# Attention and feed-forward block: z in the two halves of one PSUM bank, two output projections of four in score banks, projections ahead of z on TensorE, V projected in slots 3 and 6 with two staging buffers

## The diff under test

z of pair `pr` goes to half `pr % 2` of `zp`. Of a head's four output projections the middle two go to the upper banks of the score tiles, which the short tiles (up to 512 keys) leave unused, and the other two stay in `zp`. So z of the third and the fourth pair has no wait for an accumulation any more, that of the first and second keeps it, and the score tiles of 5 and 6 blocks wait for the middle pairs' accumulation. TensorE does its projection ahead of z and of the output projection. V is projected in slots 3 and 6 (6 and 7 in the later half of a turn), its biased copy `vraw` has two buffers, and its high and low parts come 3 and 4 slots after. VectorE takes the rotary parts first in its slot and the accumulation and the low part of z after the maxima; ScalarE takes the exponentials and sums before z; GpSimd adds the rotary halves 2 slots after the projection instead of 3 and takes their low part 3 after instead of 4. `wt` becomes two tensors, the one for even pairs two of eight rows shorter.

```diff
@@ -62,7 +62,7 @@
...
-SCORE_RING, TP_RING, RAW_RING, VRAW_RING, GU_RING, ACC_RING, Y_RING = 2, 2, 3, 1, 2, 4, 1
+SCORE_RING, TP_RING, RAW_RING, VRAW_RING, GU_RING, ACC_RING, Y_RING = 2, 2, 3, 2, 2, 4, 1
 WS_RING, E_RING = 2, 4
@@ -81,13 +81,13 @@
...
-PJ_SLOTS, VP_SLOTS, TURN_VP_SLOTS = (0, 2, 4, 5), (6, 7), (6, 7)
-ADD_LAG, LOW_LAG, HI_LAG = 3, 4, 3
-V_HI_LAG, V_LO_LAG = 2, 2
-
...
-
-W_SPLIT_SLOTS = (9, 13, 18, 20)
+PJ_SLOTS, VP_SLOTS, TURN_VP_SLOTS = (0, 2, 4, 5), (3, 6), (6, 7)
+ADD_LAG, LOW_LAG, HI_LAG = 2, 3, 3
+V_HI_LAG, V_LO_LAG = 3, 4
+
...
+
+W_SPLIT_SLOTS = (9, 12, 15, 20)
@@ -168,13 +168,13 @@
...
         qk = sb("qk", [P, 2, 2, 2, SEQ], F32R)
-        wt = sb("wt", [P, 2, 2, TILES, 2 * P], F32R)
+        wt = [sb("wt0", [P, 2, TILES - 2, 2 * P], F32R), sb("wt1", [P, 2, TILES, 2 * P], F32R)]
         zt = sb("zt", [P, 2, 2, 2 * P], F32R)
...
         w_stage = sb("w_stage", [P, WS_RING, W_CHUNK])
-        vraw = sb("vraw", [P, 2, 2 * DH])
+        vraw = sb("vraw", [P, VRAW_RING, 2, 2 * DH])
         e_sb = sb("e_sb", [P, E_AT[-1]])
@@ -199,7 +199,7 @@
...
         h_hl = [x_[:, 1, 0:HT * HALF].rearrange("p (h n) -> p h n", h=HT) for x_ in (qk_flat, v_flat)]
-        dn_hl = [wt[:, 0, q, 1:1 + HT, :] for q in range(2)]
+        dn_hl = [wt[0][:, q, 0:HT, :] for q in range(2)]
@@ -330,6 +330,14 @@
...
+        def z_cols(pr):
+
+            return zp[:, 2 * P * (pr % 2):2 * P * (pr % 2 + 1)]
+
+        def out_bank(pr):
+
+            return sc[:, pr % 4 - 1, 512:1024] if pr % 4 in (1, 2) else zp[:, :]
+
@@ -557,6 +565,8 @@
...
                 pe.wait_ge(negmax_ready, it * SLOTS + tile + 1)
+                if i in (4, 5):
+                    pe.wait_ge(acc_done, it * ITER_PAIRS + 4 * head + i - 6 + ACC_RING)
                 for at, key, n in score_pieces(i):
@@ -584,12 +594,13 @@
...
                     pe.wait_ge(v_lo, it * ITER_VP + 2 * head + 4 + VRAW_RING)
-                pe.wait_ge(acc_done, it * ITER_PAIRS + pr + ACC_RING)
+                if p < 3:
+                    pe.wait_ge(acc_done, it * ITER_PAIRS + pr - (p == 2) + ACC_RING)
                 for s in range(2 * p + 2):
                     key = 2 * p + 1 if s == 0 else s - 1
-                    last = product(zp[:, 0:256],
+                    last = product(z_cols(pr),
                                    [v_sb[:, head // 2 % 2, q, key, DH * (head % 2):DH * (head % 2 + 1)] for q in range(2)],
-                                   [wt[:, pr % 2, q, s, :] for q in range(2)], s == 0, s == 2 * p + 1)
+                                   [wt[pr % 2][:, q, s, :] for q in range(2)], s == 0, s == 2 * p + 1)
                 last.then_inc(z_ready, 1)
@@ -600,8 +611,10 @@
...
                     pe.wait_ge(ws_lo, it * ITER_WS + W_CHUNKS * (head // 2 + 1) + WS_RING)
+                if pr % 4 in (1, 2):
+                    pe.wait_ge(negmax_ready, it * SLOTS + 2 * pr + 6 - pr % 4 + SCORE_RING)
                 for j in range(2):
-                    last = product(zp[:, 256 * j:256 * (j + 1)], [zt[:, pr % 2, q, P * j:P * (j + 1)] for q in range(2)],
+                    last = product(out_bank(pr)[:, 256 * j:256 * (j + 1)], [zt[:, pr % 2, q, P * j:P * (j + 1)] for q in range(2)],
                                    [wo[:, head // 2 % 2, q, head % 2, :] for q in range(2)])
@@ -618,10 +631,6 @@
...
                     scores(s + 2, it)
-                if s % 2 and s >= 3 and not (last and s - 3 >= SLOTS):
-                    weigh_values((s - 3) // 2, it)
-                if s % 2 == 0 and s >= 4 and not (last and s - 4 >= SLOTS):
-                    project_out((s - 4) // 2, it, fetch, turn)
                 vp = vp_at(s, last, turn)
@@ -638,6 +647,10 @@
...
                     project_qk(it * ITER_PJ + n, head // 2 % 2, head % 2, c)
+                if s % 2 and s >= 3 and not (last and s - 3 >= SLOTS):
+                    weigh_values((s - 3) // 2, it)
+                if s % 2 == 0 and s >= 4 and not (last and s - 4 >= SLOTS):
+                    project_out((s - 4) // 2, it, fetch, turn)
                 if turn is not None and s in TURN_NORM:
@@ -742,6 +755,7 @@
...
                         pe.wait_ge(negmax_ready, it * SLOTS + SLOTS + u + 1)
+                        pe.wait_ge(acc_done, it * ITER_PAIRS + ITER_PAIRS - 2 + u + ACC_RING)
                     if u == 0:
@@ -771,7 +785,7 @@
...
                 act.wait_ge(vraw_ready, n + 1)
-                copy(v_sb[:, ring, 0, 2 * unit:2 * unit + 2, :], vraw[:, :, :]).then_inc(v_hi, 1)
+                copy(v_sb[:, ring, 0, 2 * unit:2 * unit + 2, :], vraw[:, unit % VRAW_RING]).then_inc(v_hi, 1)
@@ -794,7 +808,7 @@
...
                 act.wait_ge(z_ready, it * ITER_PAIRS + pr + 1)
-                copy(zt[:, pr % 2, 0, :], zp[:, 0:256]).then_inc(z_hi, 1)
+                copy(zt[:, pr % 2, 0, :], z_cols(pr)).then_inc(z_hi, 1)
@@ -802,27 +816,27 @@
...
                     act.wait_ge(tp_ready, it * ITER_CHUNKS + n + 1)
-                    copy(wt[:, tile // 2 % 2, 0, at:at + count, P * (i % 2):P * (i % 2 + 1)],
+                    copy(wt[tile // 2 % 2][:, 0, at:at + count, P * (i % 2):P * (i % 2 + 1)],
                          tp[:, tp_bank(n, turn), 0:P * count].rearrange("p (j n) -> p j n", n=P)).then_inc(wt_hi, 1)
...
+                if not (last and s >= SLOTS):
+                    exps(s, it)
                 vp = vp_at(s - V_HI_LAG, last, turn)
...
                     v_high(it * ITER_VP + n, pair % 2, unit)
+                if s >= 2 and not (last and s - 2 >= SLOTS):
+                    sums(s - 2, it)
                 if s % 2 == 0 and s >= 4 and not (last and s - 4 >= SLOTS):
                     z_high((s - 4) // 2, it)
-                if not (last and s >= SLOTS):
-                    exps(s, it)
-                if s >= 2 and not (last and s - 2 >= SLOTS):
-                    sums(s - 2, it)
-                if s >= 1 and not (last and s - 1 >= SLOTS):
-                    wt_high(s - 1, it, turn)
                 pj = pj_at(s - HI_LAG, last)
...
                     qk_high(it * ITER_PJ + n, c, head % 2)
+                if s >= 1 and not (last and s - 1 >= SLOTS):
+                    wt_high(s - 1, it, turn)
                 if not (last and s + 2 >= SLOTS):
@@ -975,19 +989,19 @@
...
-            def v_bias(n, ring, bank=None):
+            def v_bias(n, ring, unit, bank=None):
                 dve.wait_ge(vp_ready, n + 1)
...
                 for j in range(2):
-                    last = nc.vector.tensor_tensor(vraw[:, j, :], bank[:, 256 * j:256 * (j + 1)],
+                    last = nc.vector.tensor_tensor(vraw[:, unit % VRAW_RING, j, :], bank[:, 256 * j:256 * (j + 1)],
                                                    bias_sb[:, ring, 0:2 * DH], ALU.add)
...
                 at = slice(2 * unit, 2 * unit + 2)
-                low(v_sb[:, ring, 1, at, :], vraw[:, :, :], v_sb[:, ring, 0, at, :]).then_inc(v_lo, 1)
+                low(v_sb[:, ring, 1, at, :], vraw[:, unit % VRAW_RING], v_sb[:, ring, 0, at, :]).then_inc(v_lo, 1)
@@ -1029,13 +1043,13 @@
...
                     row = acc[:, 2 * (pr % 4) + j, :]
-                    last = nc.vector.scalar_tensor_tensor(row, zp[:, 256 * j:256 * (j + 1)], rinv[:, at + j:at + j + 1], row,
+                    last = nc.vector.scalar_tensor_tensor(row, out_bank(pr)[:, 256 * j:256 * (j + 1)], rinv[:, at + j:at + j + 1], row,
                                                           ALU.mult, ALU.add)
...
                 dve.wait_ge(z_hi, it * ITER_PAIRS + pr + 1)
-                low(zt[:, pr % 2, 1, :], zp[:, 0:256], zt[:, pr % 2, 0, :]).then_inc(z_lo, 1)
+                low(zt[:, pr % 2, 1, :], z_cols(pr), zt[:, pr % 2, 0, :]).then_inc(z_lo, 1)
@@ -1043,20 +1057,22 @@
...
                     dve.wait_ge(wt_hi, it * ITER_CHUNKS + n + 1)
-                    hi, lo = [wt[:, tile // 2 % 2, q, at:at + count, P * (i % 2):P * (i % 2 + 1)] for q in range(2)]
+                    hi, lo = [wt[tile // 2 % 2][:, q, at:at + count, P * (i % 2):P * (i % 2 + 1)] for q in range(2)]
                     low(lo, tp[:, tp_bank(n, turn), 0:P * count].rearrange("p (j n) -> p j n", n=P), hi).then_inc(wt_lo, 1)
...
                 projected_out = s % 2 == 0 and s >= 4 and not (last and s - 4 >= SLOTS)
-                if s % 2 and s >= 5 and not (last and s - 5 >= SLOTS):
-                    accumulate((s - 5) // 2, it, b)
+                pj = pj_at(s - 1, last)
+                if pj:
+                    n, head, c = pj
+                    if c == 0 and head % 2 == 0:
+                        dve.wait_ge(bias_in[head // 2 % 2], it * 16 + 16 * (head // 4 + 1))
+                    rotate_parts(it * ITER_PJ + n, c, head)
                 vp = vp_at(s - V_LO_LAG, last, turn)
...
                     v_low(it * ITER_VP + n, pair % 2, unit)
-                if projected_out:
-                    z_low((s - 4) // 2, it)
                 if not (last and s + 1 >= SLOTS):
@@ -1069,22 +1085,20 @@
...
```

(40 more changed lines are left out.)

## The computation

```python
q, k, v = [einsum('bpd,hde->bphe', layernorm(x), W) + b for W, b in ((W_Q, b_Q), (W_K, b_K), (W_V, b_V))]
q, k = apply_rotary(q, cos, sin), apply_rotary(k, cos, sin)
scores = where(causal, einsum('bqhd,bkhd->bhqk', q, k) / sqrt(128), 0)
max_v = max(abs(scores), axis=-1)
sgn = sign(scores)
attn_w = sgn * exp(sgn * scores - max_v)
attn = attn_w / (sum(abs(attn_w), axis=-1) + 1e-6)
z = einsum('bkhd,bhqk->bqhd', v, attn)
x = x + einsum('bqhd,hdm->bqm', z, W_O) + b_O
n = layernorm(x)
x = x + qlinear(silu(qlinear(n, gate)) * qlinear(n, up), down)   # qlinear: einsum(x, (wq - 128) * scale)
```

## Where the time went without the edit

| | |
|---|---|
| time, median of 3 runs | 2275.42 us (2274.09 to 2275.88) |
| the profiled execution: its own time | 2276.86 us |
| the profiled execution: span | 2275.0 us |
| TensorE matmul busy | 2133.5 us (94%) |
| VectorE busy | 1931.5 us (85%) |
| ScalarE busy | 1699.7 us (75%) |
| GpSimd busy | 1665.0 us (73%) |
| chain that ended last, by engine | TensorE 66%, VectorE 18%, issue 4%, GpSimd 4%, DMA 4%, ScalarE 3% |
| mean granted TensorE clock | 0.988 |

### One profiled run, no edit

One profiled execution on the slowest core, in us unless ns is written; L12 is line 12 of the kernel. 1 busy time (PEld: TensorE's weight loads), 2 busy tenths in 40 slices (PEclk: granted clock), 3 DMA queues, 4 the chain that ended last, 5 costly groups with the idle time before them and its releaser, 6 DMA issues.

```text
span 2275.0 us, 42848 instructions
## 1 busy us (share of the span) xinstructions
PE 2133.5 (94%) x14336; PEld 1942.4 (85%) x14336; DVE 1931.5 (85%) x4678; ACT 1699.7 (75%) x3623; POOL 1665.0 (73%) x1849
## 2 busy tenths in 40 slices
PE   4999999998999999989999999989999999879998
PEld 3888888888989999978999999888999999868887
DVE  5999999988898989988899999979999999976643
ACT  2878777877888888877888888868888888774332
POOL 2878777777888888877888888768888888652222
PEclk8999999999999999999999999999999999999999
DMA  5232322332322222322222222323222222111000
GB/s 196 54 90 88 93 84 76 99 92 77 100 76 74 73 78 77 92 62 81 82 75 66 75 75 77 96 63 110 77 77 72 60 68 75 48 54 47 19 19 28
DMA packets 76810, 172.16 MB, mean 76 GB/s; under 512 B 11440, under 2 KB 28208, under 8 KB 72496
## 3 DMA queue, kind: packets, MB, share of 16 engines
q1 hardware_dynamic: 76592, 169.43, 25.6%
HBM read 78.16 MB, written 24.12 MB: 45 GB/s over the span
## 4 chain that ended last, share of the span: by engine, by line
PE 66%; DVE 18%; issue 4%; POOL 4%; DMA 4%; ACT 3%; SPq 0%; DVEq 0%; POOLq 0%; ACTq 0%
PE zp L518 21%; PE sc L518 18%; PE mb L518 16%; PE tp L577 7%; DVE e_sb L1009 5%; PE tp L518 3%; DVE raw L973 3%; DMA swp<-raw 2%; DVE part L975 2%; DVE acc L1032 1%; DVE wt L912 1%; POOL e_sb L1247 1%; POOL swp L1235 1%; ACT zt L764 1%; POOL qk L1240 1%
## 5 line engine op out<-in xcount | busy, mean ns | idle before, releaser
L1247 POOL TENSOR_TENSOR e_sb<-e_sb,sg 128x128 f32<-128x128 f32 (+7 forms) x512 | 692.7, 1353 | 220.5 <-ACT e_sb L786 220.3
L518 PE MATMUL sc<-qk 128*128 128x256 f32 (+2 forms) x2304 | 545.8, 364 | 17.8 <-DVE neg_max L1015 11.2
L518 PE MATMUL zp<-wt,v_sb 128*128 128x256 f32 x3840 | 509.8, 286 | 37.1 <-DVE acc L1032 37.0
L518 PEld LDWEIGHTS zp<-wt,v_sb 128*128 128x128 f32 x3840 | 491.1, 193 | 55.3 <-issue 43.5
L786 ACT ACTIVATE e_sb<-e_sb,neg_max 128x128 f32<-128x128 f32 (+7 forms) x512 | 397.8, 777 | 44.9 <-DVE neg_max L1015 44.5
L518 PEld LDWEIGHTS sc<-qk 128*128 128x128 f32 x2304 | 376.8, 191 | 58.4 <-DVE neg_max L1015 12.7
L912 DVE TENSOR_TENSOR wt<-tp,wt 128x512 fp32r<-128x512 f32 (+3 forms) x768 | 396.5, 544 | 12.9 <-ACT wt L764 9.2
L518 PE MATMUL mb<-xt,wqkv 128*128 128x512 f32 x1512 | 395.4, 397 | 11.1 <-DVE part L975 10.8
L1009 DVE CUSTOM_DVE_ANT_0 e_sb<-sc,sg 128x128 f32<-128x128 f32 (+7 forms) x512 | 382.5, 747 | 20.5 <-POOL sg L1228 19.8
L764 ACT ACTIVATE wt<-tp 128x512 fp32r<-128x512 f32 (+3 forms) x768 | 348.2, 490 | 67.4 <-PE tp L577 63.5
L1235 POOL TENSOR_TENSOR swp<-swp,part 128x512 f32<-128x512 f32 x256 | 355.6, 1389 | 57.5 <-DMA swp<-raw 57.5
(11 more groups left out here) (87 smaller groups left out, 2753.3 us busy)
## 6 DMA issues: line engine op xcount, KB each, us to landing
swp<-raw SPq DMA_DIRECT2D x512, 128.0 KB, 2.3
wqkv<-wqkv_kept SPq DMA_DIRECT2D x24, 1536.0 KB, 7.0
wqkv_kept<-wqkv SPq DMA_DIRECT2D x8, 1536.0 KB, 5.5
wo<-wo_kept SPq DMA_DIRECT2D x24, 512.0 KB, 3.3
w_stage<-w_attn SPq DMA_DIRECT2D x32, 256.0 KB, 3.1
bias_sb<-biases SPq DMA_DIRECT2D x32, 130.0 KB, 2.3
xn<-x SPq DMA_DIRECT2D x4, 1024.0 KB, 5.7
wo_kept<-wo SPq DMA_DIRECT2D x8, 512.0 KB, 7.0
```

Of the source, the lines that this page charges most:

```text
L518: last = nc.tensor.matmul(dst, stat[a], mov[c], start=start and n == 0, stop=stop and n == 2, skip_group_check=not check)
L1247: nc.gpsimd.tensor_tensor(e, e, sg_tile(tile), ALU.mult).then_inc(w_ready, 1)
```

## Forecast, written ahead of the run

TensorE was taken to set the pace (matmuls busy 1799.54 of 1890 us), VectorE following with 1692.81 us. The terms summed as 2275.4 - 24 - 15 + 6 = 2242 us, with a range of 2205 to 2278 us.

## On the chip

Slower: a run takes 0.82% more time than it did.

The changed kernel takes 2292.65 us (median of 4 runs, 2289.01 to 2295.76), against 2274.76 us of the kernel before on the same chip: a ratio of 1.0082 with a 95% interval of 1.006 to 1.0104, so it is 0.8% slower. The profiled execution took 2295.76 us and has a span of 2293.9 us, 18.9 us more than before, at a mean granted clock of 0.980 (0.988 before).

A forecast was written before the change was run, and what follows sets the result against it.

The forecast's parts named there:

- 24 us off the wait for the accumulation: TensorE's z waiting for VectorE's accumulation, 32.5 us: third and fourth pairs lose it, the others get a projection ahead; 24 us less.
- 15 us off the wait for the projections' bank: Projections waiting for VectorE to read `mb`, 30.9 us: rotary parts first and V in slot 3 take away 15 us.
- 6 us added for the late low part of z: Low parts of z come late in VectorE's slot and delay the output projection, which waited 2.5 us; 6 us added.
- The score tiles' new waits: Score tiles on TensorE wait for accumulations done slots earlier; claimed to cost nothing.
- its rival: GpSimd's early rotary addition waits for swapped halves, delaying weights and transposes: about 2300 us; chance of slower 0.16.
- half of 128 us: Rival's share reaching TensorE, from GpSimd waiting about 0.5 us in most of its 256 rotary additions.
- 33 us not kept: In the rival, the forecast net gain (- 24 - 15 + 6) that fails to come.
- The base: TensorE's idle time from 140 to 2030 us, 90 us, where the change's possible gain was said mainly to lie.
- the 33 us forecast: Net gain forecast for the whole kernel: - 24 - 15 + 6 us, from 2275.4 to 2242 us.

## Review

### Why the prediction was wrong

The prediction was 2242 us, 1.5% faster; the kernel takes 2292.65 us, 0.8% slower than the 2274.76 us before.

**The main cause.** In the last of each batch's four iterations, the turn, VectorE also works on the rows of the next batch (in the last turn, on those of the feed-forward part). In slots 19 and 27 of a turn that work (their scaling, 3 to 4 us, or the low part of their transposes) stands just ahead of an accumulation for which z of a head's first pair waits. The change put the rotary parts, the low part of V and the maxima in front of that accumulation. In the second turn z then waited 3.83 and 4.54 us where it had waited 1.78 and 0.91 us; over the four turns these waits grew from 9.0 to 29.1 us. With only these accumulations back at the head of VectorE's slot, two slots in each of four turns, and all else as changed, the kernel took 2273.69 us: 19.0 us less, the time of the kernel before (ratio 0.9994, 0.9982 to 1.0006). TensorE's wait for the accumulation fell from 32.0 to 12.0 us in the same run.

**The step that failed: 24 us off the wait for the accumulation.** The wait fell by 0.5 us, from 32.5 to 32.0 us. I took the 32.5 us from a table over 1890 us, as if each head had its share. The trace of before has these waits in the turns, the last heads and the first batch: eleven ordinary heads (590 to 918 us; ordinary are the 32 heads away from the turns, the first twelve and the last four) show none. Of the waits in a turn, the fourth pair's indeed vanished (z of 24 matmuls in the second turn waited 2.03 us before and not at all after), and in the last four heads and the feed-forward part, where the accumulation's waits fell from 14.2 to 6.8 us, the change won 6.7 us. But the first pair's waits grew as much as the others fell. Two things were wrong for them. The prediction gave the first and second pair a projection ahead of z; in slots 19 and 27 of a turn there is none, as V is projected in slots 6 and 7 there, and these eight z follow the scores directly. And that the accumulation moved back by 2.1 and 3.6 us in VectorE's slot was not counted, though the diff shows it. (The third pair, said to lose its wait, keeps one in the code, for an accumulation two slots older; no z of 18 matmuls shows a wait for it after the change.)

**The clock made the waits dearer, and had no term.** Around the three turns the kernel became 23.5 us longer, 16.1 us of it idle time of TensorE. The rest is busy time: the granted clock stood at 0.50 for 44.4 us there instead of 13.7 us, and the six matmuls behind a wait of 3.83 us took 1.62 us, where they had taken 0.94 us behind a wait of 1.78 us. With the eight accumulations moved back it stood there for 20.5 us.

**15 us off the wait for the projections' bank.** As a wait this came true and more: 30.9 to 11.5 us. As time it didn't. Half of it, 15.0 us, lay in the first batch, and there, in heads 2 to 12, TensorE waits 9.5 us for `wt` and 8.1 us for the weights instead (0.4 and 1.4 us before); the first twelve heads took 3.0 us more. In ordinary heads the wait had been 0.33 us a head.

**6 us added for the late low part of z** had the right sign but was too large: that wait grew from 2.5 to 4.8 us, by 2.3 us. **The score tiles' new waits** cost nothing to be seen, as forecast: no wait of the scores for the accumulation shows among TensorE's waits.

**What wasn't counted.** TensorE's wait for the weights rose by 24.7 us (5.9 to 30.6) and for `wt` by 11.5 us (8.2 to 19.7). The prediction had the first as its rival, by the early rotary addition, at about 2300 us. (Its sum doesn't come out: half of 128 us on top of 33 us not kept would be 2339 us, and 2306 us with the 33 us kept.) Its mechanism is there, and smaller at TensorE than put: GpSimd's wait for the swapped halves rose from 19.2 to 192.0 us. It isn't what set the changed kernel back behind the kernel before: with only the eight accumulations moved it stayed at 191.6 us, and the net loss was gone. It has its price in places: with the rotary chain of GpSimd and ScalarE put back alone, that wait fell to 4.7 us and TensorE's for the weights to 3.7 us, the turns and the first twelve heads got 9.1 and 5.8 us shorter, but the ordinary heads 18.3 us longer, and the kernel took 2299.70 us. With the rotary addition 2 slots behind the projection in the kernel before, where VectorE makes the parts late, the time was 2496.86 us, 219 us above the 2278.24 us measured beside it. So the early addition is bearable only with the parts first, and then it pays.

**The base was too large.** The prediction set the 90 us in which TensorE was idle as what could be won. It is also a sum of places: eleven ordinary heads have 5.3 us of waits in 327.8 us. An ordinary head takes 29.7 us before and after, and the 32 of them moved by 0.9 us. With 32 of 64 heads out of reach, the 33 us forecast had to come from the turns, the first batch and the end, which weren't looked at one by one.

**What stays open:** the first turn of the version with early accumulations is still 8 us longer than before (174.8 against 166.6 us). One wait of 6.1 us of TensorE for the weights lies there, behind a wait of GpSimd for a swap; no run takes that one away alone. Nor was it shown which order makes the ordinary heads longer when the old rotary chain is put back; the waits of VectorE for GpSimd's denominators (104.6 us) and low parts (59.5 us) are the candidates. No run takes V's slots, the slots of the weights' splitting or the two tensors of `wt` by themselves.

### What to carry to other kernels

Before a wait of a table over the whole run is counted as a gain, ask for the same table in one steady stretch and in each irregular one: a total divided by the number of tiles invents gains where there are none. Where an order in an engine's slot changes, look at the slots that carry extra work, since the op that was first there covered a wait that the ordinary slots don't have. A lag and the place in the slot are one choice: with the rotary addition a slot later in the changed order the kernel took 2304.92 us, some 9 us more than the changed kernel once each is measured against the kernel before, and with it a slot earlier in the old order 2496.86 us, 219 us more than the kernel before. And where a wait grows, look at the granted clock behind it: here 7.4 of the 23.5 us lost around the turns were slower matmuls and not idle time.

### What the runs showed of the hardware

The low part of V, a VectorE subtraction of two operands in SBUF, takes 0.68 us or 1.5 to 1.8 us, for the most part, for one and the same shape. The view of the tile `v_sb`, before and after (duration in ns, min/median/max):

```profile
L912 DVE TENSOR_TENSOR v_sb<-vraw,v_sb x128: 674/1566/1764, 34.6 to 1983.4; 128x512 fp32r<-128x512 f32 x128
```

```profile
L926 DVE TENSOR_TENSOR v_sb<-vraw,v_sb x128: 678/683/1843, 34.3 to 2010.8; 128x512 fp32r<-128x512 f32 x128
```

Above 1 us are 116 of 128 before and 49 after. Laid over GpSimd's instructions, the long ones last 1.61 us (before) and 1.74 us (after) on average and have GpSimd busy for 1.60 and 1.69 us of it; the 79 short ones after have it busy for 0.12 us. Each of the 165 long ones begins while a GpSimd instruction runs, and each ends 0.54 to 0.56 us behind the end of one. The new place in the slot spared VectorE 56 us (195.4 to 139.5 us busy), and no gain from it is to be seen: the ordinary heads take 29.7 us before and after. The Trainium skill, "SBUF — State Buffer", section "Who interferes with whom", says that a VectorE instruction with two inputs in SBUF contends with a GpSimd instruction that reads SBUF, and that the port pair the two engines share is an exclusive lock. By that rule the trace agrees: the long ones lie under GpSimd's work and nearly all of the short ones beside it, with most of them near 0.68 us or above 1.5 us (107 of 128 before, 122 after).
